# The last batch's expert layer computed densely for all 1024 tokens, with dense low parts made ahead of the sums

## What was changed

All eight tiles of the last batch are computed densely, 32 steps of one expert and 512 tokens each (two steps per expert); only three batches are sorted, 36 quads. The last batch is no longer ranked, scattered or fetched. In a dense step both low parts come ahead of the sums of the step before. Fetched rows are added in two parts per tile (two of four rows each), in slots of half a quad or half a dense step.

```diff
-    JH = TB
-    JU = (JT, JT, JT, JT - JH)
-    QU = [-(-(tiles * K1 + E1 - 1) // TB) for tiles in JU]
-    Q1 = sum(QU)
+    BS = B - 1
+    Q1 = BS * QB
+    STEPS = E1 * NB // B
...
-    SUMS_FROM = (23, 35, Q1 + 4)
+    SLOTS = 2 * (Q1 + STEPS)
+    SUMS_FROM = (37, 64, 2 * Q1 + 18)
+    SUMS_IN = (26, 26, 30)
...
+                    for b, t, part in sums_at(2 * q + pr):
+                        combine(b, t, part)
...
-            def combine(b, t):
+            def combine(b, t, part):
...
-                for k in range(K1):
+                for k in range(part * K1 // 2, (part + 1) * K1 // 2):
...
-            def dense_sum(e):
+            def dense_sum(s):
...
-                dve.wait_ge(yd_mm, e + 1)
-                if e > 0:
-                    dve.wait_ge(yd_done, e)
-                for t in range(JH):
+                e, half = s // 2, s % 2
+                dve.wait_ge(yd_mm, s + 1)
+                if s > 1:
+                    dve.wait_ge(yd_done, s - 1)
+                for t in range(TB):
...
-                if e == 0:
+                if s == 0:
                     output1(Q1 - 1, c)
-                    continue
-                if c == 0:
-                    dense_sum(e - 1)
-                    for b, t in sums_at(Q1 + e - 1):
-                        combine(b, t)
-            dense_sum(E1 - 1)
-            for b, t in sums_at(Q1 + E1 - 1) + [(B - 1, t) for t in range(JU[B - 1])]:
-                combine(b, t)
+                elif c == 1:
+                    dense_sum(s - 1)
+                for b, t, part in sums_at(n):
+                    combine(b, t, part)
+            dense_sum(STEPS - 1)
...
-                product(ps[:, 2 + n % 4, :], (w1_hi[:, w], w1_lo[:, w]), (xd_hi, xd_lo)).then_inc(h1_mm, 1)
+                w = slice((s // 2 * NI1 + c) * P, (s // 2 * NI1 + c + 1) * P)
+                cols = slice(s % 2 * N, (s % 2 + 1) * N)
+                product(ps[:, 2 + n % 4, :], (w1_hi[:, w], w1_lo[:, w]), (xd_hi[:, cols], xd_lo[:, cols])).then_inc(h1_mm, 1)
```

More of the change, by code:

```diff
@@ L56, in build @@
     SB = QB * TB
-    JH = TB
-    JU = (JT, JT, JT, JT - JH)
-    QU = [-(-(tiles * K1 + E1 - 1) // TB) for tiles in JU]
-    Q1 = sum(QU)
-    assert QU[0] == QB and QU[1] == QB and QU[2] == QB and JH * P == TB * P
+    BS = B - 1
+    Q1 = BS * QB
+    STEPS = E1 * NB // B
     XS1 = 4
     AT_ONCE = 4
-    SUMS_FROM = (23, 35, Q1 + 4)
+    SLOTS = 2 * (Q1 + STEPS)
+    SUMS_FROM = (37, 64, 2 * Q1 + 18)
+    SUMS_IN = (26, 26, 30)
     def sums_at(slot):
-        return [(b, t) for b, first in enumerate(SUMS_FROM) for t in range(JT) if first + 13 * t // 8 == slot]
+        return [(b, u // 2, u % 2) for b in range(BS) for u in range(2 * JT)
+                if SUMS_FROM[b] + SUMS_IN[b] * u // (2 * JT) == slot]
+    SUMMED_0 = (SUMS_FROM[0] + SUMS_IN[0]) // 2
+    assert SUMS_FROM[-1] + SUMS_IN[-1] <= SLOTS
     xs_dram = [nc.dram_tensor(f"xs_scratch{g}", (ST * P, D), F32, kind="Internal").ap() for g in range(G)]
@@ L72, in build @@
     x2_dram = nc.dram_tensor("x2_scratch", (B, S, D), F32, kind="Internal").ap()
-    xs1_dram = [nc.dram_tensor(f"xs1_scratch{b}", (QU[b] * N, 2 * D), F16, kind="Internal").ap() for b in range(B)]
-    ys1_dram = [nc.dram_tensor(f"ys1_scratch{b}", (QU[b] * N, D), F32, kind="Internal").ap() for b in range(B)]
+    xs1_dram = [nc.dram_tensor(f"xs1_scratch{b}", (QB * N, 2 * D), F16, kind="Internal").ap() for b in range(BS)]
+    ys1_dram = [nc.dram_tensor(f"ys1_scratch{b}", (QB * N, D), F32, kind="Internal").ap() for b in range(BS)]
     with ExitStack() as ctx:
@@ L205, in build @@
         selc = sb("selc", [P, E1], F16)
-        comb = sb("comb", [P, JH, E1])
+        comb = sb("comb", [P, JT, E1])
         b1_cols = sb("b1_cols", [P, E1, NI1])
@@ L258, in build @@
             s_hi[:].rearrange("p t c n -> p (t c n)"), s_lo[:].rearrange("p t c n -> p (t c n)"),
-            xT_hi[:, 0:2 * S], xT_lo[:, 0:2 * S])]
-        xd_hi, xd_lo = xT_hi[:, 2 * S:2 * S + N], xT_lo[:, 2 * S:2 * S + N]
+            xT_hi[:, 0:2 * S])]
+        xd_hi, xd_lo = xT_hi[:, 2 * S:3 * S], xT_lo[:, 2 * S:3 * S]
         zeros16 = zeros.bitcast(F16)
@@ L353, in build @@
         r_tex = sem("r_tex")
-        scattered1 = [sem(f"scattered1_{b}") for b in range(B)]
+        scattered1 = [sem(f"scattered1_{b}") for b in range(BS)]
         gath1 = [[sem(f"gath1_{b}_{t}") for t in range(TB)] for b in range(2)]
@@ L464, in _ @@
                 sp.dma_start(c_raw[row:row + E1, F1:F1 + D], L1_ffn_b2).then_inc(in_rows1, 16)
-            for b in range(B):
-                for k in range(QU[b] * TB // JT):
+            for b in range(BS):
+                for k in range(SB // JT):
                     sp.dma_start(xs1_dram[b].rearrange("(k p r) d -> k p (r d)", p=P, r=JT)[k], zeros16).then_inc(zinit1, 16)
@@ L509, in rows_in @@
                 if k == 0:
-                    sp.wait_ge(scattered1[b], 16 * JU[b] * K1)
+                    sp.wait_ge(scattered1[b], 16 * JT * K1)
                 if q == 0:
@@ L536, in _ @@
                     rows_out(q - 3)
-                if q - 3 == SUMS_FROM[0] + 2 * JT:
+                if q - 3 == SUMMED_0 + 1:
                     result(0, 0)
                     result(0, 1)
-            for b in range(1, B):
-                for h in range(JU[b] // TB):
+            for b in range(1, BS):
+                for h in range(2):
                     result(b, h)
-            sp.wait_ge(yd_done, E1)
-            sp.dma_start(out_per[B - 1][:, N:2 * N],
-                         x[:, NT - JH:NT, :].rearrange("p j d -> p (j d)")).then_inc(y_out, 16)
+            for h in range(2):
+                sp.wait_ge(yd_done, STEPS - 1 + h)
+                sp.dma_start(out_per[BS][:, h * N:(h + 1) * N],
+                             x[:, BS * JT + TB * h:BS * JT + TB * (h + 1), :].rearrange("p j d -> p (j d)")).then_inc(y_out, 16)
             sp.wait_ge(y_out, 16 * NB)
@@ L627, in dispatch @@
                     pool.wait_ge(zinit1, 16 * (Q1 * TB // JT))
-                for t in range(JU[b]):
+                for t in range(JT):
                     for k in range(K1):
@@ L635, in collect @@
                 for par in range(2):
-                    pool.wait_ge(y_st1[par], 16 * (sum(QU[:b + 1]) // 2))
+                    pool.wait_ge(y_st1[par], 16 * (QB * (b + 1) // 2))
                 if b >= 2:
                     pool.wait_ge(yadd1, JT * (b - 1))
-                for t in range(JU[b]):
+                for t in range(JT):
                     for k in range(K1):
@@ L941, in _ @@
                     token_normals(B - 1, q - 1)
-                if q == 2:
-                    token_high(B - 1)
                 if q in (3, 4):
@@ L947, in _ @@
                     act.wait_ge(r_t32, 2 * B)
-                    nc.scalar.copy(xd_hi, xT32[:, 1, :]).then_inc(xd_hi_done, 1)
+                    nc.scalar.copy(xd_hi, xT32[:].rearrange("p a n -> p (a n)")).then_inc(xd_hi_done, 1)
                 if q == 6:
                     token_exp(B - 1)
-            for n in range(2 * Q1, 2 * Q1 + E1 * NI1):
-                buf, e, c = n % 4, (n - 2 * Q1) // NI1, n % NI1
-                bias = b1_cols[:, e, c:c + 1]
+            for n in range(2 * Q1, 2 * Q1 + STEPS * NI1):
+                buf, s, c = n % 4, (n - 2 * Q1) // NI1, n % NI1
+                bias = b1_cols[:, s // 2, c:c + 1]
                 act.wait_ge(h1_mm, n + 1)
@@ L956, in _ @@
                 nc.scalar.activation(h32[:, buf, :], ps[:, 2 + buf, :], ACT.Gelu, scale=1.0 / WS, bias=bias)
-                if e < 2:
+                if s < 2:
                     act.wait_ge(y1_mm, n - 3)
                 else:
-                    act.wait_ge(yd_mm, e - 1)
+                    act.wait_ge(yd_mm, s - 1)
                 nc.scalar.activation(h_hi[:, buf, :], ps[:, 2 + buf, :], ACT.Gelu, scale=1.0 / WS, bias=bias).then_inc(gelu1, 1)
-                if e == 0:
+                if s == 0:
                     low_sums(Q1 - 1, c)
@@ L1339, in token_positions, with token_gates @@
                 nc.vector.tensor_copy(pos1[:, b, :], posf1[:]).then_inc(r_pos, 1)
+                token_gates(b)
+            def token_gates(b):
                 dve.wait_ge(r_exp1, b + 1)
@@ L1346, in dense_gates @@
             def dense_gates():
[L1348 to L1351, removed]
+                gates = gate1[:, BS, :].rearrange("p (t k) -> p t k", k=K1)
+                link(TT(hit1, eq1, gates.unsqueeze(3).to_broadcast([P, JT, K1, E1]), ALU.mult))
+                nc.vector.tensor_reduce(comb[:], hit1.rearrange("p t k e -> p t e k"), AX_X, ALU.add).then_inc(r_comb, 1)
             def tile_experts(b):
[L1355 to L1359, removed]
+                tiles = slice(b * SB, (b + 1) * SB)
+                link(TT(ended1, ends1[:, b, :].unsqueeze(1).to_broadcast([P, SB, E1]),
+                        jf1[:].unsqueeze(2).to_broadcast([P, SB, E1]), ALU.is_le))
```

(87 more changed lines are left out.)

## The program it belongs to

```python
logits = hidden_states @ router_w + router_b
probs = softmax(logits); topw, topi = top_k(probs, 4)
topw = topw / sum(topw)
combine = sum(one_hot(topi, 16) * topw[..., None], axis=2)
for e in range(16):                      # w1: 128 -> 256, w2: 256 -> 128
    hmid = gelu(x @ w1[e] + b1[e])       # exact gelu
    acc = acc + (hmid @ w2[e] + b2[e]) * combine[:, e, None]
x = x + acc
```

## Where the time went without the edit

| | |
|---|---|
| Median of 3 | 755.18 us |
| Profiled execution's own time | 759.89 us |
| Its span | 757.5 us |
| TensorE matmul busy | 537.0 us (71%) |
| VectorE busy | 533.8 us (70%) |
| ScalarE busy | 427.0 us (56%) |
| GpSimd busy | 331.2 us (44%) |
| Mean granted TensorE clock | 0.861 |

### Its profile

How to read it: one execution, slowest core, us unless ns; L and a number is a source line. 1 busy time by engine, 2 the same in 40 slices (tenths; PEclk the granted TensorE clock), 3 DMA queues, 4 the chain that set the end, 5 groups by cost and what they waited for, 6 DMA issues and landing times.

```text
span 757.5 us, 16884 instructions
## 1 busy us (share of the span) xinstructions
PE 537.0 (71%) x5801; PEld 417.1 (55%) x5812; DVE 533.8 (70%) x1412; ACT 427.0 (56%) x808; POOL 331.2 (44%) x337
## 2 busy tenths in 40 slices
PE   2462730899987673977979856578888988887672
PEld 1231630798864231743736546567877887855451
DVE  4579984466695877776798874767755777666766
ACT  3673640356645572486585754487666766664551
POOL 4000047400610078022037677775777776777300
PEclk9776555699999695887998988699999999998987
DMA  7993004632422003010001124157999989852101
GB/s 193 400 419 124 1 28 131 220 83 58 127 58 84 0 19 121 30 55 2 2 18 50 46 62 86 50 155 150 175 173 180 169 186 167 191 132 64 42 1 42
DMA packets 117199, 81.33 MB, mean 107 GB/s; under 512 B 57504, under 2 KB 105328, under 8 KB 117120
## 3 DMA queue, kind: packets, MB, share of 16 engines
q1 hardware_dynamic: 107904, 61.36, 29.9%
q0 software_dynamic: 9216, 18.89, 10.8%
HBM read 25.69 MB, written 42.99 MB: 91 GB/s over the span
## 4 chain that ended last, share of the span: by engine, by line
PE 37%; DVE 30%; ACT 11%; DMA 8%; issue 6%; POOL 5%; SPq 2%; DVEq 0%; ACTq 0%; POOLq 0%
PE ps L1512 4%; PE ps L1513 4%; PE ps L1514 4%; DMA xs_t<-xs_scratch 3%; DVE h_parts L1375 3%; PE ps L1521 3%; PE ps L1694 3%; DMA wA<-xs_scratch 2%; POOL xs_scratch L592 2%; DVE x L1448 2%; PE ps L1783 2%; DVE x L1461 2%; PE ps L1785 2%; PE ps L1784 2%; ACT xh L665 2%
## 5 line engine op out<-in xcount | busy, mean ns | idle before, releaser
L1432 DVE TENSOR_TENSOR h_parts<-h,h_parts 128x512 f16<-128x512 f32 x88 | 61.3, 696 | 58.4 <-ACT h_parts L795 56.0
L1512 PE MATMUL ps<-wB,w_hi 128*128 128x128 f16 x368 | 84.3, 229 | 10.6 <-issue 5.5
L1694 PE MATMUL ps<-w_parts,h_parts 128*128 x352 | 73.0, 274 | 18.3 <-DVE h_parts L1432 9.0
L1513 PE MATMUL ps<-wB,w_hi 128*128 128x128 f16 x368 | 83.7, 227 | 0.0
L1514 PE MATMUL ps<-wB,w_lo 128*128 128x128 f16 x368 | 83.5, 227 | 0.0
L793 ACT ACTIVATE h<-ps 128x512 f32<-128x512 f32 x88 | 52.9, 601 | 49.5 <-PE ps L1679 45.9
L641 POOL DMA_INDIRECT stage_a<-ys_scratch,pos x64 | 67.9, 1061 | 24.1 <-issue 24.1
L1679 PE MATMUL ps<-sel,c_rows 128*128 128x128 f16 x352 | 78.3, 223 | 0.0
L1695 PE MATMUL ps<-w_parts,h_parts 128*128 x352 | 67.7, 219 | 0.0
L592 POOL DMA_INDIRECT xs_scratch<-h,pos x16 | 17.0, 1064 | 98.3 <-DVE pos L1129 93.7
L641 POOL DMA_INDIRECT stage_b<-ys_scratch,pos x48 | 50.9, 1060 | 15.5 <-issue 14.0
(11 more groups left out here) (311 smaller groups left out, 2167.6 us busy)
## 6 DMA issues: line engine op xcount, KB each, us to landing
xs_scratch<-ysb SPq DMA_DIRECT2D x28, 512.0 KB, 7.1
ys_scratch<-ysb SPq DMA_DIRECT2D x56, 256.0 KB, 2.4
xs_t<-xs_scratch SPq DMA_DIRECT2D x12, 256.0 KB, 3.2
x<-in_L_attn_x_dram SPq DMA_DIRECT2D x4, 512.0 KB, 6.2
stage_a<-in_L_ffn_W_dram SPq DMA_DIRECT2D x1, 2048.0 KB, 8.6
stage_b<-in_L_ffn_W_dram SPq DMA_DIRECT2D x1, 2048.0 KB, 14.0
stage_a<-in_L_ffn_w_dram SPq DMA_DIRECT2D x1, 2048.0 KB, 12.0
stage_b<-in_L_ffn_w_dram SPq DMA_DIRECT2D x1, 2048.0 KB, 17.6
```

The costliest lines, as they stand in the source:

```text
L1432: TT(h_lo[:, buf, :], h32[:, buf, :], h_hi[:, buf, :], ALU.subtract).then_inc(lo1, 1)
L1512: mm(out, a[0], b[0], start=True, stop=False)
L1513: mm(out, a[0], b[1], start=False, stop=False)
L1694: mm(o, h_hi[:, buf, cols], both, start=c == 0, stop=False)
```

## Forecast, written ahead of the run

Three nearly even engines were to bound the dense steps at 3.25 us: start near 635 us, last of 32 steps' Gelus near 736, 9 to 10 us more, 745.5 us profiled; median 743 us, range 733 to 757.

## On the chip

The kernel now needs 2.7% less time.

The changed kernel takes 735.77 us (median of 4 runs, 730.49 to 738.68) against 754.68 us before: a ratio of 0.973, 95% interval 0.9663 to 0.9797. It is faster by about 2.7%.

A forecast was written before the change was run, and what follows sets the result against it.

The forecast's parts named there:

- The serial loop: Dense step of before: low part, sum of previous output, fetched rows, other low part, then TensorE's next output; 4.6 us a step.
- The pace after: Changed dense step: TensorE 2.86 us, ScalarE 2.76, VectorE 2.5 plus 0.7 with fetched rows; with some waiting 3.25 us.
- the toll for waiting: Changed dense step: some waiting stays between three even engines, so 3.25 us against TensorE's 2.86 us of work.
- The earlier start of the dense stage: End of the sorted quads: 36 instead of 44 start the dense stage about 34 us earlier, near 635 us.
- The tail: End of the kernel before: 16 additions of four sorted tiles, up to 754.4 us, are gone after the change.
- The fetches: Fetched rows of sorted tiles: fetches end well before their sums in the new order; no size given.
- The rival: Dense steps: engines hand over late, clock dips, 3.9 us a step, 763 us; chance 0.10 of slower by over 1%.

## Afterwards

### Why the prediction was right, and where its size was off

**The main cause of the gain** is the order on VectorE within a dense step: both low parts ahead of the sums. With that alone put into the kernel before, 44 quads and 16 dense steps kept, the kernel took 735.63 us, a ratio of 0.9722, as far down as the whole change (733.73 us, 0.9729, on the same chip). With the old order put back into the changed kernel it took 763.29 us, more than the kernel before (755.11 us beside it).

**The serial loop, forecast as the cost of a step before: right.** The low part of chunk 1 waited in VectorE's in-order queue behind a sum that needed the previous output, and TensorE's next output waited for that low part. A step took 4.55 us. It comes apart, by changes to the kernel before, as follows. Matmuls that only fill TensorE's waits hold the clock at 1.00 and leave 4.22 us, so the fallen clock cost 0.33 us, most of it in three steps of 6.6 us in whose stretches the clock was between 0.66 and 0.88. Moving the fetched rows behind the lows leaves 3.54 us, also at clock 1.00, so they cost 0.68 us. Moving the dense sum as well leaves 3.08 us, another 0.46 us. The three make 1.47 us a step, or 23 us over 15.5 steps. That split is an estimate from one profiled execution each: the filled kernel kept the whole loop, the other two shortened it, and the execution of before was a long one. The medians give less to the clock, 754.65 against 758.26 us or 0.23 us a step, and 19.5 us to the whole order (755.11 to 735.63 us). Their order of size is the same: some 11 us for the rows (754.65 to 743.58), 8 for the closed loop (743.58 to 735.63, on two chips) and 3.6 for the clock.

**The pace after, forecast at 3.25 us a step because three engines with 2.5 to 2.9 us of work each would wait for one another: mis-sized.** It measured 3.00 us. This is the term that failed: 0.25 us over 31 steps is 8 us, of the 12 us between the forecast span of 745.5 us and the measured 733.7. The forecast put the last step's Gelus near 736 us; they began at 725.1 us. From there to the end the forecast had 9 to 10 us, and it took 8.6.

The engines were less even than the forecast had them, because it added up durations, and an engine starts its next instruction before the duration of the last is over. In the changed kernel ScalarE's four Gelus of a step, and VectorE's sums, two fetched rows and two low parts, stand so (start, us):

```profile
677.85 0.69 ACT L958 ACTIVATE h<-ps,b_cols 128x512 f32<-128x512 f32 x1 [0.59 <-PE ps L1515]
678.44 0.68 ACT L963 ACTIVATE h_parts<-ps,b_cols 128x512 f16<-128x512 f32 x1
679.01 0.69 ACT L958 ACTIVATE h<-ps,b_cols 128x512 f32<-128x512 f32 x1
679.58 0.70 ACT L963 ACTIVATE h_parts<-ps,b_cols 128x512 f16<-128x512 f32 x1
```

```profile
675.29 1.12 DVE L1470 SCALAR_TENSOR_TENSOR x<-ps,comb,x 128x128 f32<-128x128 f32 x4
676.33 0.73 DVE L1454 SCALAR_TENSOR_TENSOR x<-stage_a,gate,x 128x128 f32<-128x128 f32 x2
676.97 1.29 DVE L1497 TENSOR_TENSOR h_parts<-h,h_parts 128x512 f16<-128x512 f32 x2
678.18 1.12 DVE L1470 SCALAR_TENSOR_TENSOR x<-ps,comb,x 128x128 f32<-128x128 f32 x4
```

The Gelus start 0.57 to 0.59 us apart, so four take 2.3 us and not the forecast 2.76; the Gelus of the kernel before already stood 0.58 us apart (700.97 and 701.55 us). VectorE's step with rows takes 2.89 us, from 675.29 to 678.18 (the next one 3.01), and not 3.2. TensorE's 2.86 us was right: the last six steps, after the last rows, took 2.86 us each, and in most steps before them 2.89 and 3.01 us, or within 0.01 of that, take turns. Of 31 steps four took 3.56 to 3.67 us. So the toll for waiting, 0.39 us over the busiest engine in the forecast, came out at 0.14. From 640 to 690 us TensorE was busy 48.21 of 50 us and VectorE 48.56, while ScalarE, with less to do, waited 9.6 us for TensorE. TensorE's wait for low parts in the dense steps, 20.3 us before, was 2.8 us in the changed kernel and 2.3 us with the order alone put into the kernel before (676 to 718 us): the order had made nearly all of it.

**The earlier start of the dense stage, forecast near 635 us: right within 3 us.** It began at 631.8 us. Eight quads fewer are worth 34.7 us, and 2.8 us came ahead of the quads. A second profiled execution of the changed kernel started its quads at 476.6 us, where the first had 479.9, so that much can be scatter.

**The tail, forecast as gone: right.** From the last dense sum to the end 10.3 us became 2.5 us, since no fetched tile is left to add there.

**The fetches, forecast as never late: right.** VectorE's additions of fetched rows never waited for GpSimd in the changed kernel's dense steps.

**The rival, late hand-overs and a dipping clock with 3.9 us a step: did not come.** The granted clock was 1.00 from 631 us to the end. With the old order put back into the changed kernel the rival's size does come, 3.79 us a step and 763.29 us, but by another way: the closed loop, at clock 1.00.

**What the prediction did not say** is that its two halves are of unequal worth. It called the change a trade of quads for dense steps plus a better order. Given the new order, the trade itself returns nothing that can be measured. Between the order alone and the whole change the profiled executions differ by 36.1 us less for quads (188.0 to 151.9), 45.2 us more for dense steps (54.2 to 99.4), 7.8 us less for the tail and 2.0 us less ahead of the quads: 0.7 us in all. Given the old order, the trade loses: 763.29 against 755.11 us. The whole change came out at 735.77 us, inside the forecast 733 to 757 us, and 7 us under the 743 us that was named.

Whether adding the fetched rows in two parts matters is not settled. By whole tiles the kernel took 740.75 us (0.9712 to 0.986), an interval that overlaps that of the change (0.9654 to 0.9804), with 3.10 us a step. Its share is small beside the order's.

### What to carry to other kernels

In an in-order queue, put what another engine waits for ahead of what only must be done by the end, and above all ahead of anything that itself waits for that engine; moving two statements was worth 2.8% here, as much as the whole change. Where a change has an order in it and a new split of the work, cost each alone: the trade of 8 quads and the summing tail (36.1 and 7.8 us) for 16 more dense steps (45.2 us) was even in the new order and a loss in the old. Cost an engine's row of like instructions by the distance of their starts and not by their durations: four Gelus of 0.69 us took 2.3 us and not 2.76, and ScalarE, which by durations looked as full as TensorE, waited for it in almost every step.

### What the runs showed of the hardware that was not expected

The granted clock fell though the waits were short. In the kernel before, TensorE's longest wait for a low part in the dense steps was 1.9 us and yet the clock was 0.87 and 0.91 in the two stretches. Matmuls of 512 columns started 0.43 us apart at 719 us, the pace of 1.2 GHz, and 0.22 us apart at 705 us, that of 2.4 GHz:

```profile
704.59 0.38 PE L1512 MATMUL ps<-xT_hi,w_hi 128*128 128x512 f16 x1
704.80 0.38 PE L1513 MATMUL ps<-xT_lo,w_hi 128*128 128x512 f16 x1
...
718.41 0.63 PE L1512 MATMUL ps<-xT_hi,w_hi 128*128 128x512 f16 x1
718.84 0.63 PE L1513 MATMUL ps<-xT_lo,w_hi 128*128 128x512 f16 x1
```

The pace did not fall within the wait: TensorE waited 1.95 us, began again at 716.52 us with 56 ns from start to start, and only from 717.77 us on, in the middle of that output, were the starts 0.11 us apart; from 721.17 us they were 56 ns apart again. In the changed kernel with the old order TensorE waited 23.3 us for low parts from 640 to 750 us, 1.3 us at the longest, and the clock stayed at 1.00. What decides between the two no run here shows. The Trainium skill, in "TensorE: Matmul & The Clock Gate", section "Part 1: The HAM clock gate", has just these two rates, and start-to-start distances of 426.7 and about 215.7 ns for 512 columns; the trace agrees.

Work that nobody reads made the kernel faster. Three to six extra matmuls of 512 columns in each dense step, put where TensorE waited, kept the clock at 1.00 and took the time to 0.9953 (0.9927 to 0.9978) of before.

Matmuls of 128 columns, each with a weight load of its own, ran at 56 ns from start to start: 28 of them from 703.01 to 704.59 us in the kernel before. The Trainium skill, on the same page, "TensorE: Matmul & The Clock Gate", section "Back-to-back issue gap", puts such a stream of loads and matmuls at about 81 ns each; here the measurement is lower and decides.
